# Two half tiles with their own experts in each late tile of a two-layer graph and mixture-of-experts kernel

**Trace summary.** How to read it: one execution, slowest core, us unless ns; L and a number is a source line. 1 busy time by engine, 2 the same in 40 slices (tenths; PEclk the granted TensorE clock), 3 DMA queues, 4 the chain that set the end, 5 groups by cost and what they waited for, 6 DMA issues and landing times.

```text
span 1436.1 us, 20672 instructions
## 1 busy us (share of the span) xinstructions
PE 1321.9 (92%) x6536; PEld 820.6 (57%) x6536; DVE 929.0 (65%) x2672; ACT 649.5 (45%) x1109; POOL 449.6 (31%) x450
## 2 busy tenths in 40 slices
PE   5999999999999999999899999999998999999840
PEld 2344445445445454545788888366666666766530
DVE  7866868777786868685622223877776777662223
ACT  3445343434444444444444444655554555444310
POOL 2102020202021121202665554213322332377772
PEclk9999999999999999999999999999999999999985
DMA  9698999788888888886576553788888888646436
GB/s 322 246 375 322 333 339 351 275 323 289 312 318 300 327 294 329 301 269 244 167 283 242 183 179 101 296 295 310 319 313 281 317 318 292 210 137 187 139 95 219
DMA packets 117565, 386.12 MB, mean 269 GB/s; under 512 B 20177, under 2 KB 49651, under 8 KB 88144
## 3 DMA queue, kind: packets, MB, share of 16 engines
q1 hardware_dynamic: 77488, 327.06, 65.1%
q10 hardware_dynamic: 27136, 33.93, 6.7%
q0 software_dynamic: 12832, 23.81, 4.6%
HBM read 332.80 MB, written 57.41 MB: 272 GB/s over the span
## 4 chain that ended last, share of the span: by engine, by line
PE 25%; DVE 11%; issue 8%; POOL 5%; DMA 3%; ACT 2%; POOLq 0%; DVEq 0%; SPq 0%; ACTq 0%
PE d L865 6%; POOL y_scratch L1833 4%; DVE adj_over_wb L396 3%; PE u L932 2%; POOL rows_scratch L1824 2%; PE u L850 2%; PE agg L932 1%; PE agg L937 1%; PE u L937 1%; PE u L852 1%; PE u L851 1%; PE agg L939 1%; PE agg L938 1%; ACT h L1120 1%; PE u L939 1%
## 5 line engine op out<-in xcount | busy, mean ns | idle before, releaser
L759 PE MATMUL agg<-m,xn 128*128 128x512 f32 (+1 forms) x800 | 401.6, 584 | 0.0
L1084 ACT ACTIVATE mabs<-m 128x512 f32<-128x512 f32 (+1 forms) x400 | 239.7, 617 | 305.1 <-DVE m L1587 204.3
L1587 DVE TENSOR_TENSOR m<-s,ring 128x512 f32<-128x512 f32 (+1 forms) x400 | 268.6, 675 | 144.5 <-PE s L735 125.7
L735 PE MATMUL s<-ymov,ysta 128*128 128x512 f32 (+1 forms) x400 | 263.2, 658 | 22.7 <-DVE m L1587 13.7
L1824 POOL DMA_INDIRECT rows_scratch<-xrow,idx x160 | 169.7, 1060 | 295.9 <-DVE xrow L1327 103.8
L1833 POOL DMA_INDIRECT y_scratch<-yo,ids x164 | 162.2, 989 | 91.7 <-issue 57.2
L759 PEld LDWEIGHTS agg<-m,xn 128*128 128x128 f32 x800 | 151.7, 190 | 68.3 <-issue 48.3
L735 PEld LDWEIGHTS s<-ymov,ysta 128*128 128x128 f32 x400 | 76.0, 190 | 150.4 <-issue 92.1
L396 DVE TENSOR_TENSOR adj_over_wb<-ring,adj_over_wb 128x512 fp32r<-128x512 f32 (+1 forms) x216 | 138.9, 673 | 34.2 <-ACT adj_over_wb L1186 31.7
L1810 POOL TENSOR_TENSOR rstd<-vareps,mhalf 128x4 f32<-128x4 f32 x30 | 38.1, 1271 | 366.5 <-DVE vareps L1239 366.5
L1186 ACT CAST adj_over_wb<-ring 128x512 fp32r<-128x512 f32 (+1 forms) x216 | 125.8, 607 | 52.7 <-PE agg L939 26.6
(11 more groups left out here) (259 smaller groups left out, 2072.6 us busy)
## 6 DMA issues: line engine op xcount, KB each, us to landing
ring<-in_adj_in SPq DMA_DIRECT2D x180, 1024.0 KB, 6.0
ring<-in_adj_out SPq DMA_DIRECT2D x30, 1024.0 KB, 7.7
wb<-blob_scratch SPq DMA_DIRECT2D x27, 834.0 KB, 4.6
rows_scratch<-yo ACTq DMA_DIRECT2D x81, 260.0 KB, 7.2
stage<-in_adj_out SPq DMA_DIRECT2D x19, 1024.0 KB, 8.9
ring<-in_adj_in SPq DMA_DIRECT2D x20, 784.0 KB, 4.9
xt<-rows_scratch SPq DMA_DIRECT2D x54, 260.0 KB, 3.8
wbz<-blob_scratch SPq DMA_DIRECT2D x27, 193.0 KB, 3.1
```

The source lines that it names most:

```text
L735: pe.matmul(sbank[s % 2][:, 0:width(k)], ysta[:, s * P:(s + 1) * P], ymov[:, k % 2, 0:width(k)], start=True, stop=True).then_inc(s_made, 1)
L759: pe.matmul(abank[:, 0:n], xn[:, b, :], m[:, b % M_BUFS, 0:n], start=b == 0, stop=b == NB - 1).then_inc(S["agg_blocks"], 1)
L1084: act.activation(mabs[:, b % ABS_BUFS, 0:width(k)], m[:, b % M_BUFS, 0:width(k)], ACT.Abs).then_inc(abs_made, 1)
L1587: dve.tensor_tensor(m[:, s % M_BUFS, 0:width(k)], sbank[s % 2][:, 0:width(k)], slot_part(LOAD_AT[k, l, False][0], s % LB, width(k)), ALU.m ...
```

**Starting point.**

| what | value |
|---|---|
| median of 3 runs | 1447.32 us (1442.83 to 1450.9) |
| the profiled execution | 1437.82 us, span 1436.1 us |
| PE (TensorE) busy | 1321.9 us, 92% |
| DVE (VectorE) busy | 929.0 us, 65% |
| ACT (ScalarE) busy | 649.5 us, 45% |
| POOL (GpSimd) busy | 449.6 us, 31% |
| DMA | 386.12 MB, mean 269 GB/s |

**Computes.**

```python
x = x + gnn0(layernorm(x), adj, h0, y)       # (adj * (y @ y.T)) / its row sums, times x
x = x + ffn0(layernorm(x))                   # shared FFN 128-512-128, and the top 2 of 8 experts 128-512-128
x = x + gnn1(layernorm(x), adj, adj)         # [x, adj @ x, diag(adj @ adj)] @ weight + bias
x = x + ffn1(layernorm(x))                   # the top 2 of 8 experts 128-256-128

# the expert part of ffn0 (ffn1 has gate weights without the renormalisation, and a bias on the gate)
rw = softmax(x @ Wr);  topw, topi = top_k(rw, 2);  topw = topw / sum(topw)
out = sum over the two chosen e of  topw[e] * (gelu(x @ W1p[e] + b1p[e]) @ W2p[e] + b2p[e])
```

**Patch.** A late tile holds two halves of 256 rows, each with its own first row, expert and weights. With halves the worst case needs 15 late tiles (30 halves) instead of 18, so a layer has 24 tiles and not 27. A second set of weight buffers lies over `stage`, which is free by then. The up matmuls, gelu and bias addition of a late tile are done per half, on 256 columns or two of the four row blocks; the down matmuls stay as they are but take the weights of their half. Rows are loaded in two pieces and weights as two records. The layer-1 record in DRAM now holds the up weights too, written once by eight more stores from ScalarE's queue, so that one load per half brings it.

```diff
 EARLY = -(-(2 * SEEN * CW - E * (TILE - 1)) // TILE)
-LATE = TILES - EARLY
+PARTS = (2,2)
+LATE = tuple(-(-((2 * CH * CW - EARLY * TILE + E * (TILE // n - 1)) // (TILE // n)) // n) for n in PARTS)
+LATE_PARTS = tuple(t * n for t, n in zip(LATE, PARTS))
+TILES, END = EARLY + LATE[0], 2 * EARLY + sum(LATE)
...
+    wb_more = over("wb_more", [P, WB_BUFS, BLOB[0]], F32R, "stage")
+    wbz_more = over("wbz_more", [P, WB_BUFS, BLOB[1]], F32, "stage")
...
+    def parts_of(t):
+        return PARTS[tile_layer(t)] if t % TILES >= EARLY else 1
+
+    def part_columns(t):
+        n = CW // parts_of(t)
+        return [slice(i * n, (i + 1) * n) for i in range(parts_of(t))]
...
+    def tile_weights(t, i):
+        if tile_layer(t):
+            return (wbz, wbz_more)[i][:, t % WB_BUFS, :]
+        return (wb, wb_more)[i][:, t % WB_BUFS, :]
...
 load_tile (SyncE):
+            if t == TILES + EARLY:
+                sp.wait_ge(SZ["agg_blocks"], CH * NB)
-            sp.dma_start(xt[:, t % XT_BUFS, :, :],
-                         rows_dram[bass.ds(row, TILE), :].rearrange("(p q) d -> p q d", q=TB)
+            for i in range(n):
+                at = listed(t, i)
+                row = sp.value_load(table[0:1, layer, 0, at:at + 1], min_val=0, max_val=LAST_ROW)
+                sp.dma_start(xt[:, t % XT_BUFS, i * TB // n:(i + 1) * TB // n, :],
+                             rows_dram[bass.ds(row, TILE // n), :].rearrange("(p q) d -> p q d", q=TB // n)
+            for i in range(n):
+                e = sp.value_load(table[0:1, layer, 1, at:at + 1], min_val=0, max_val=E - 1)
+                whole = tile_weights(t, i) if layer else tile_weights(t, i).bitcast(F32)
+                sp.dma_start(whole, blob_dram[layer][bass.ds(e, 1)].rearrange("o p f -> (o p) f")
...
 tile_up_part (TensorE), layer 1 and then layer 0:
-                pe.matmul(u[:], tile_part(t, "first", hb), tile_xz[:, t % 2, :], start=True, stop=True
+                for i, at in enumerate(part_columns(t)):
+                    last = pe.matmul(u[:, at], tile_part(t, "first", hb, i), tile_xz[:, t % 2, at], start=True, stop=True)
-            pe.matmul(u[:], tile_part(t, "high", hb), high, start=True, stop=False)
-            pe.matmul(u[:], tile_part(t, "high", hb), low, start=False, stop=False)
-            pe.matmul(u[:], tile_part(t, "low", hb), high, start=False, stop=True).then_inc(tile_up, 1)
+            for i, at in enumerate(part_columns(t)):
+                pe.matmul(u[:, at], tile_part(t, "high", hb, i), high[:, at], start=True, stop=False)
+                pe.matmul(u[:, at], tile_part(t, "high", hb, i), low[:, at], start=False, stop=False)
+                last = pe.matmul(u[:, at], tile_part(t, "low", hb, i), high[:, at], start=False, stop=True)
...
 tile_down_part:
-                                 tile_part(t, "down", hb), start=hb == 0 and q == 0, stop=hb == hid - 1,
+                                 tile_part(t, "down", hb, q * parts_of(t) // TB), start=hb == 0 and q == 0, stop=hb == hid - 1,
...
 store_rest (ScalarE):
+            elif i == hid + 1:
+                act.dma_start(blob_dram[layer][e, :, 0:hid * D], w1_1[e]).then_inc(rest_written, 16)
...
 tile_gelu_part (ScalarE):
-            act.activation(h[:, n % H_BUFS, :], ubank[n % 2][:], ACT.Gelu, bias=tile_part(t, "bias1", hb)
+            for i, at in enumerate(part_columns(t)):
+                last = act.activation(h[:, n % H_BUFS, at], ubank[n % 2][:, at], ACT.Gelu, bias=tile_part(t, "bias1", hb, i))
...
 make_table (VectorE) lists 30 halves instead of 18 tiles:
+            parts, n = PARTS[layer], LATE_PARTS[layer]
+            rows, at = TILE // parts, slice(EARLY, EARLY + LATE_PARTS[layer])
...
 tile_out (VectorE):
+            for i, at in enumerate(part_columns(t)):
+                q = TB // parts_of(t)
+                last = dve.tensor_tensor(yb[:, at].rearrange("p (q d) -> p q d", q=q),
+                                         dbank[t % 2][:, at].rearrange("p (q d) -> p q d", q=q),
+                                         tile_part(t, "bias2", 0, i).unsqueeze(1).to_broadcast([P, q, D]), ALU.add)
```

More of the change, by code:

```diff
@@ L40 @@
 REGION = CH * CW
-TILES = (2 * CH * CW + E * (TILE - 1)) // TILE
 SLOTS = E * REGION + TILE
@@ L45 @@
 EARLY = -(-(2 * SEEN * CW - E * (TILE - 1)) // TILE)
-LATE = TILES - EARLY
+PARTS = (2,2)
+LATE = tuple(-(-((2 * CH * CW - EARLY * TILE + E * (TILE // n - 1)) // (TILE // n)) // n) for n in PARTS)
+LATE_PARTS = tuple(t * n for t, n in zip(LATE, PARTS))
+TILES, END = EARLY + LATE[0], 2 * EARLY + sum(LATE)
+LISTED = EARLY + max(LATE_PARTS)
 TILE_STEPS = (8, 4)
@@ L55 @@
 FAR = 1e30
-REST_OF = tuple(E * (hid + 1) + 1 for hid in HID)
+REST_OF = tuple(E * (hid + 1 + layer) + 1 for layer, hid in enumerate(HID))
 REST = sum(REST_OF)
 BLOB = (3 * D * HID[0] + D + HID[0], 2 * D * HID[1] + D + HID[1])
-RECORD = (BLOB[0], BLOB[1] - D * HID[1])
 def pairs_of(k):
@@ L222, in bass_two_layer_gnn_moe_kernel @@
     absum = term
-    passed = aggf[:, 0:LATE * E].rearrange("p (t e) -> p t e", e=E)
-    shifted = aggf[:, CW - LATE * E:].rearrange("p (t e) -> p t e", e=E)
-    over_limit = aggf[:, LATE * E:LATE * E + E * CH].rearrange("p (e c) -> p e c", e=E)
     passed0 = ffn[:, 0:EARLY * E].rearrange("p (t e) -> p t e", e=E)
@@ L277, in bass_two_layer_gnn_moe_kernel @@
     limit = sb("limit", [P, E, CH])
-    tiles = sb("tiles", [P, TILES])
+    tiles = sb("tiles", [P, max(LATE_PARTS)])
     inner = sb("inner", [P, TB])
+    inner_half = sb("inner_half", [P, TB // 2])
     ntile = sb("ntile", [P, E])
@@ L285, in bass_two_layer_gnn_moe_kernel @@
     shift = sb("shift", [P, 2, E])
[L286 to L290, removed]
+    tile_e = sb("tile_e", [P, LISTED])
+    tile_row = sb("tile_row", [P, LISTED])
+    tile_end = sb("tile_end", [P, LISTED])
+    table = sb("table", [P, 2, 2, LISTED], U32)
+    drop = sb("drop", [P, max(LATE) * TB])
     ids = sb("ids", [P, YO_BUFS[1], TB], U32)
@@ L307, in bass_two_layer_gnn_moe_kernel @@
     rows_dram = nc.dram_tensor("rows_scratch", [SLOTS, ROW], F32, kind="Internal").ap()
-    blob_dram = [nc.dram_tensor(f"blob_scratch{i}", [E, P, RECORD[i]], F32, kind="Internal").ap() for i in range(2)]
+    blob_dram = [nc.dram_tensor(f"blob_scratch{i}", [E, P, BLOB[i]], F32, kind="Internal").ap() for i in range(2)]
     b2_dram = nc.dram_tensor("b2_scratch", [E, 2, D], F32, kind="Internal").ap()
@@ L444, in tile_layer, with listed, xt_count, tile_part @@
         return 0 if t < TILES else 1
-    def tile_part(t, what, hb=0):
+    def parts_of(t):
[3 more added lines that the diff above has]
+        return [slice(i * n, (i + 1) * n) for i in range(parts_of(t))]
+    def listed(t, i):
+        late = t % TILES - EARLY
+        return EARLY + late * parts_of(t) + i if late >= 0 else t % TILES
+    def tile_weights(t, i):
+        if tile_layer(t):
+            return (wbz, wbz_more)[i][:, t % WB_BUFS, :]
+        return (wb, wb_more)[i][:, t % WB_BUFS, :]
+    def xt_count(t):
+        return sum(16 * parts_of(u) for u in range(t % XT_BUFS, t + 1, XT_BUFS))
+    def tile_part(t, what, hb=0, i=0):
         hid = HID[tile_layer(t)]
@@ L452, in tile_part @@
                  "bias2": (rest + hid * D, D), "bias1": (rest + (hid + 1) * D + hb, 1)}[what]
+        part = tile_weights(t, i)[:, at:at + n]
         if tile_layer(t):
-            return wbz[:, t % WB_BUFS, at:at + n]
-        part = wb[:, t % WB_BUFS, at:at + n]
+            return part
         return part if what in ("high", "low") else part.bitcast(F32)
     def weights_count(t):
-        return sum(16 * (1 + tile_layer(u)) for u in range(t % WB_BUFS, t + 1, WB_BUFS))
+        return sum(16 * parts_of(u) for u in range(t % WB_BUFS, t + 1, WB_BUFS))
     def tile_halves(t):
@@ L594, in load_tile @@
                 sp.wait_ge(rows_scattered, 16 * 2 * NB * (layer + 1))
-            row = sp.value_load(table[0:1, layer, 0, t % TILES:t % TILES + 1], min_val=0, max_val=LAST_ROW)
+            if t == TILES + EARLY:
+                sp.wait_ge(SZ["agg_blocks"], CH * NB)
+            n = parts_of(t)
             wait(sp, ids_made, t - XT_BUFS + 1)
             wait(sp, yo_made, t - XT_BUFS + 1)
-            sp.dma_start(xt[:, t % XT_BUFS, :, :],
-                         rows_dram[bass.ds(row, TILE), :].rearrange("(p q) d -> p q d", q=TB)
[L600 to L605, removed]
+            for i in range(n):
[3 more added lines that the diff above has]
+                             rows_dram[bass.ds(row, TILE // n), :].rearrange("(p q) d -> p q d", q=TB // n)
+                             ).then_inc(xt_landed[t % XT_BUFS], 16)
+            for i in range(n):
+                at = listed(t, i)
+                e = sp.value_load(table[0:1, layer, 1, at:at + 1], min_val=0, max_val=E - 1)
+                if i == 0:
+                    wait(sp, yb_made, t - WB_BUFS + 1)
+                whole = tile_weights(t, i) if layer else tile_weights(t, i).bitcast(F32)
```

(90 more changed lines are left out.)

**Estimate beforehand.** TensorE was taken to bound layer 0's late tiles and GpSimd's scatters layer 1's tail. Layer 0 net -10 us (-21.4 plus 11) and layer 1 -15 us sum to about -26 us: 1421 us, range 1410 to 1437.

**After the run.** Change in run time: -2.4%.

| what | before | after |
|---|---|---|
| median | 1443.5 us (10 runs, 1436.23 to 1450.9) | 1410.08 us (10 runs, 1403.22 to 1413.22) |
| ratio after / before | | 0.9759, 95% interval 0.9733 to 0.9784 |
| the profiled execution | 1437.82 us, span 1436.1 us | 1405.52 us, span 1403.8 us |
| PE busy | 1321.9 us | 1292.6 us |
| POOL busy | 449.6 us | 427.3 us |

The kernel is 2.4% faster, 33 to 35 us by the medians and by the ratio. The forecast was 26 us. So part of the distance between the forecast 1421 us and the measured 1410 us, on the lower edge of the forecast range, is this lower start, and the difference of the two kernels tells more than the time.

A forecast was written before the change was run, and what follows sets the result against it.

The forecast's parts named there:

- The limits of the two stages: Layer 0's late tiles bound by TensorE, one every 7.13 us; layer 1's tail by GpSimd scatters every 1.28 us.
- Layer 1, forecast at -15 us: Layer 1's tail: three tiles fewer are twelve scatters of 1.28 us, -15 us; TensorE's extra work hidden behind GpSimd.
- Layer 0, three tiles fewer for -21.4 us: Layer 0's late stage: three tiles fewer at 7.13 us each take away 21.4 us.
- the cost of the halves, forecast at 0.75 us per late tile: Layer 0's up matmuls, 24 of 256 columns for 12 of 512: 0.75 us more per tile, 11 us over 15.
- The split of gelu and bias is off the path: Gelu and bias of late tiles done per half: claimed off the path, with no time added.
- The transfers as the doubt: Layer 0's late tiles: two weight records need 264 GB/s, about 390 beside adjacency loads; loading three tiles ahead covers most lag.
- the way to slower: Layer 0's records land no faster than 173 GB/s, 12 us per tile: grows 52 us, to about 1483; slower: 0.07.

**Why the direction and one layer were right, and layer 0 gained more than forecast.**

The change made the kernel 2.4% faster (1443.5 to 1410.08 us) because each layer does three tiles fewer in the stage that sets its end, and a late tile of two halves costs TensorE only 0.20 us (3%) more than a whole one: layer 0's late stage fell from 130.5 to 112.0 us, layer 1's expert stage from 161.1 to 145.2 us.

**The limits of the two stages: right.** The prediction held that TensorE bounds layer 0's late tiles (those listed after the last tokens are routed, which the change cuts in halves) and GpSimd's scatters bound layer 1. After the change TensorE is still busy for 19.56 of 20 us in the first, and scatters still follow every 1.28 us at the end of the second, where the last up matmul starts 28 us ahead of the last scatter.

**Layer 1, forecast at -15 us: right.** Three tiles are twelve scatters of 1.28 us. With half tiles in layer 1 alone the kernel was 15 us faster (ratio 0.9895) and its expert stage 14.9 us shorter; TensorE's extra work was hidden behind GpSimd as forecast.

**Layer 0, three tiles fewer for -21.4 us: right; the cost of the halves, forecast at 0.75 us per late tile: wrong.** This is the step that failed. The prediction held that the up matmuls, 24 of 256 columns instead of 12 of 512, make each late tile 0.75 us longer. They make it 0.05 us longer, and the whole tile grew by 0.20, from 7.14 to 7.34 us, so 15 tiles give back 3 us, not 11, and layer 0 kept 18.5 us where 10 were forecast. Those 8 us are the whole difference between the forecast 26 us and the measured 33 to 35. They are the balance of two errors of opposite sign: 0.70 us too much per tile for the matmuls, and 0.16 us for gelu (below) that was put at nothing. The second brought the sum nearer to the truth by luck.

The term was mis-sized because it drew a line between two rows of different kinds. It took 0.112 us for a down matmul of 128 columns and 0.26 us for an up matmul of 512, and read off 0.16 us for 256. But a down product is plain float32 and stands in the trace as two records (864 records for 27 tiles of 16 products): 0.112 us is half a product, and 128 columns take 0.22 us. An up matmul works on fp32r operands and is one record. Per column the first takes 1.75 ns and the second 0.455 (0.233 us for 512), nearly four times less. The Trainium skill's page "FP8 and Floating Point Precision", section "TensorE Precision Notes", says that true FP32 takes four passes through the array; the ratio of 3.85 here agrees with it, if an fp32r matmul is one pass.

The 0.26 us was wrong as well, but not in the direction that explains the miss: it was the rest of a tile's time divided by twelve and so contained the wait of 0.24 us for gelu. With 0.233 in its place the same line would have given 0.86 us per tile, further off still. The low end of the line is the error.

The kernel before could have told it: its up matmuls started 0.23 us apart. After the change those of 256 columns start 0.12 us apart, all at a granted clock of 1.00, the 2.4 GHz level. With only the up matmuls split in the kernel before, the tile grew from 7.14 to 7.19 us and the whole from 1443.26 to 1445.33 us, a ratio of 1.0011 whose interval (0.9991 to 1.0031) includes no change; the forecast term would have made it 13.5 us. The Trainium skill's page "TensorE: Matmul & The Clock Gate", section "Wait — 56ns, not 53.3ns?", gives the start-to-start time of warm matmuls as N / 2.4 GHz plus about 2.5 ns. By that, an estimate for 256 and 512 columns is 0.109 and 0.216 us; the trace has 0.119 and 0.233, 8 to 9% more, and agrees that splitting adds only some nanoseconds per matmul.

**"The split of gelu and bias is off the path": wrong for gelu.** ScalarE is busy for half of the time, but TensorE's third up product of each tile (three matmuls for 128 hidden units; a tile has four) needs a PSUM bank back from the tile's first gelu. Two halves of 256 columns end 0.84 us after they start, one of 512 after 0.69, and TensorE has only one up product to do in between. With only gelu split in the kernel before, a tile took 7.295 us instead of 7.14, the wait before the third product grew by the same 0.16 us, and the whole was 0.32% slower (0.12 to 0.52%). This is three quarters of what a late tile of two halves costs.

**The transfers as the doubt, and the way to slower: did not come.** The prediction's way to a slower kernel was that two weight records per tile land no faster than the 173 GB/s of before and take 12 us per tile. Its own forecast was 264 GB/s, and 390 beside the adjacency loads. 308 GB/s were carried in a stretch where 173 had been carried before, and 414 beside the adjacency, so that 173 was what the kernel asked for and not what the chip could give. The two records landed in 6.5 and 8.1 us instead of 4.6, and loading ahead by up to three tiles hid that: no wait of TensorE in the stage ended with a weight record, and the two splits, 0.05 and 0.16 us, explain the tile's whole growth of 0.20.

**What to carry to other kernels.**

Rows may be put on one line of cost against size only if they are of the same kind: same type, same number of records per product; take the spacing of neighbouring starts, not a tile's time divided by its matmuls. When work is cut into smaller pieces, ask of each engine not how busy it is but who waits for its first result: here the engine that was busy for half of the time carried most of the cost. Rounding to a tile per expert is worth removing when a tile of two halves costs 3% more and 3 tiles of 27 are saved. No run here went below 256 columns, so what still smaller pieces cost is not shown.

**What the runs showed of the hardware.**

At the start of layer 0's late stage after the change, where the adjacency is loaded beside the weight records, the DMA engines were full (share 1.02 in 740 to 760 us) at 414 GB/s, and still at 1.02 and 404 GB/s from 760 to 780 us; the highest slice of the profile page before was 375. No wait of TensorE there ended with a transfer. The Trainium skill's page "DMA: Bandwidth & Descriptors", section "Where 436 GB/s comes from", puts the ceiling of the fabric at 435 GB/s; the trace lies below it and close. So that stretch had little room left for another load; from 780 to 840 us, at a share of 0.90, there was a little more.
